# A recommendation tower whose on-chip tables are two float32r parts instead of three bfloat16 parts

### What does this kernel compute?

```python
e = jnp.stack([tbl_0[ids[:, 0]], tbl_1[ids[:, 1]], ..., tbl_25[ids[:, 25]]], axis=1)
sd = jnp.einsum('bfd,bd->bf', e, r_dense_features)
ss = jnp.einsum('bfd,bgd->bfg', e, e)
iu, ju = jnp.triu_indices(26, k=1)
z = jnp.concatenate([r_dense_features, sd, ss[:, iu, ju]], axis=1)
h = jnp.concatenate([z, r_dense_features], axis=1)        # 2048 x 607
h = jnp.maximum(h @ W_top1 + b_top1, 0.0)                 # 512
h = jnp.maximum(h @ W_top2 + b_top2, 0.0)                 # 256
y = h @ W_top3
```

### Which lines change?

The table parts and the one-hot matrices become float32r, and there are two parts instead of three. The first part is a ScalarE copy of the table, the second the difference by VectorE; the second step of ScalarE and VectorE for each table is gone. TensorE has 6 x 8 x 2 = 96 one-hot products for a tile.

```diff
--- before.py
+++ after.py
@@ -14,7 +14,7 @@
 
 
 def build(nc, io):
-    fp32, i32, bf16, fp16 = mybir.dt.float32, mybir.dt.int32, mybir.dt.bfloat16, mybir.dt.float16
+    fp32, i32, fp32r, fp16 = mybir.dt.float32, mybir.dt.int32, mybir.dt.float32r, mybir.dt.float16
     ALU = mybir.AluOpType
     ACT = mybir.ActivationFunctionType
 
@@ -133,12 +133,12 @@
         dense = sb("dense", [P, TILES * P])
         ident = sb("ident", [P, P])
         stage = sb("stage", [P, CHMAX * D])
-        parts = [sb(f"table_part{i}", [K, TABLE], bf16) for i in range(3)]
+        parts = [sb(f"table_part{i}", [K, TABLE], fp32r) for i in range(2)]
         row_of = sb("row_of", [P, CHMAX], i32)
         row_of32 = sb("row_of32", [P, CHMAX])
         hot_ids = [sb(f"hot_ids{u}", [P, HOT * P], i32) for u in range(2)]
         hot_ids16 = [sb(f"hot_ids16_{u}", [K, HOT * P], fp16) for u in range(2)]
-        onehot = [sb(f"onehot{g}", [K, onehot_columns(g)], bf16) for g in range(NH)]
+        onehot = [sb(f"onehot{g}", [K, onehot_columns(g)], fp32r) for g in range(NH)]
         feats = [sb(f"feats{u}", [P, P * PAD]) for u in range(2)]
         dots = [sb(f"dots{u}", [P, (NF - 1) * P]) for u in range(2)]
         z = [sb(f"z{u}", [P, ZC * P]) for u in range(2)]
@@ -166,8 +166,7 @@
         ids_loaded = sem("ids_loaded")
         dense_loaded = sem("dense_loaded")
         table_loaded = [sem(f"table_loaded{s}") for s in range(HOT)]
-        split = [sem(f"split{i}") for i in range(3)]
-        split_rest = sem("split_rest")
+        split = [sem(f"split{i}") for i in range(2)]
         weights_loaded = sem("weights_loaded")
         row_of_ready = sem("row_of_ready")
         ident_ready = sem("ident_ready")
@@ -431,20 +430,15 @@
 
             def split_step(s):
 
-                if s < HOT:
-                    dve.wait_ge(split[0], s + 1)
-                    dve.tensor_tensor(staged[s], staged[s], table_of(parts[0], s),
-                                      ALU.subtract).then_inc(split_rest, 1)
-                if s:
-                    dve.wait_ge(split[1], s)
-                    dve.tensor_tensor(table_of(parts[2], s - 1), staged[s - 1],
-                                      table_of(parts[1], s - 1), ALU.subtract).then_inc(split[2], 1)
+                dve.wait_ge(split[0], s + 1)
+                dve.tensor_tensor(table_of(parts[1], s), staged[s], table_of(parts[0], s).bitcast(fp32),
+                                  ALU.subtract).then_inc(split[1], 1)
 
             def tile0(u, k, t):
                 for s in range(4):
                     split_step(s)
                 empty_cold(copy, dve, 0, 0, 0, 0, 0)
-                for s in range(4, HOT + 1):
+                for s in range(4, HOT):
                     split_step(s)
                 for g in range(NH):
                     empty_hot(copy, dve, 0, 0, 0, 0, g)
@@ -551,12 +545,8 @@
 
             def split_step(s):
 
-                if s < HOT:
-                    act.wait_ge(table_loaded[s], 16 * 2)
-                    copy(table_of(parts[0], s), staged[s]).then_inc(split[0], 1)
-                if s:
-                    act.wait_ge(split_rest, s)
-                    copy(table_of(parts[1], s - 1), staged[s - 1]).then_inc(split[1], 1)
+                act.wait_ge(table_loaded[s], 16 * 2)
+                copy(table_of(parts[0], s), staged[s]).then_inc(split[0], 1)
 
             def tile0(u, k, t):
                 for u in range(2):
@@ -565,7 +555,7 @@
                     split_step(s)
                 for i in range(2):
                     empty_cold(copy, act, 1, 0, 0, 0, i)
-                for s in range(5, HOT + 1):
+                for s in range(5, HOT):
                     split_step(s)
                 for g in range(NH):
                     empty_hot(copy, act, 1, 0, 0, 0, g)
@@ -627,13 +617,13 @@
                 bank_free(b, turn)
                 for s, f in enumerate(group):
                     if isinstance(t, int) and t == 0:
-                        pe.wait_ge(split[2], hot.index(f) + 1)
+                        pe.wait_ge(split[1], hot.index(f) + 1)
                     for c in range(chunks_of[f]):
                         rows_at, hots = table_at[f] + c * D, onehot_at(g, s, c)
                         for i, part in enumerate(parts):
                             last = pe.matmul(tp[b][:, s * P:(s + 1) * P], part[:, rows_at:rows_at + D],
                                              onehot[g][:, hots:hots + P], start=c == 0 and i == 0,
-                                             stop=c == chunks_of[f] - 1 and i == 2)
+                                             stop=c == chunks_of[f] - 1 and i == 1)
                 last.then_inc(tp_ready[b], 1)
 
             def transposes(u, k, t, i):
```

### Where does the old version spend its time?

How to read it: one execution, slowest core, us unless ns; L and a number is a source line. 1 busy time by engine, 2 the same in 40 slices (tenths; PEclk the granted TensorE clock), 3 DMA queues, 4 the chain that set the end, 5 groups by cost and what they waited for, 6 DMA issues and landing times.

```text
span 437.6 us, 11157 instructions
## 1 busy us (share of the span) xinstructions
PE 378.8 (87%) x4450; PEld 372.6 (85%) x4450; DVE 229.6 (52%) x572; ACT 178.5 (41%) x322; POOL 311.1 (71%) x331
## 2 busy tenths in 40 slices
PE   0076889989989898989899898989899898988597
PEld 0065888989989898989899898989899898988596
DVE  5566534765463727465564727374655636344052
ACT  3453341444353444344452534354443434346051
POOL 5877777777777777777777777777777777777210
PEclk9998899999999999999999999999999999999889
DMA  7994221323323232323223142323223231222100
GB/s 191 284 275 102 76 72 51 93 67 81 80 53 108 53 101 56 101 59 91 66 54 106 49 107 53 98 59 98 62 73 84 54 106 49 71 57 66 31 10 10
DMA packets 29510, 36.74 MB, mean 84 GB/s; under 512 B 8983, under 2 KB 21589, under 8 KB 29364
## 3 DMA queue, kind: packets, MB, share of 16 engines
q0 software_dynamic: 10368, 21.03, 18.4%
q1 hardware_dynamic: 17108, 9.95, 9.2%
q10 hardware_dynamic: 2016, 5.51, 4.0%
HBM read 33.37 MB, written 0.01 MB: 76 GB/s over the span
## 4 chain that ended last, share of the span: by engine, by line
PE 40%; POOL 38%; issue 16%; DMA 2%; DVE 2%; ACT 0%; POOLq 0%; DVEq 0%
POOL rows L314 38%; PE tp L634 16%; PE gp L664 12%; PE h1p L676 4%; PE tp L645 3%; DMA rows<-in_tbl,idx 2%; PE h2p L686 2%; PE h1p L674 1%; DVE feats L344 1%; PE gp L785 1%; DVE onehot L383 0%; ACT feats L515 0%; DVE w1z L390 0%; PE gp L776 0%; PE h1p L686 0%
## 5 line engine op out<-in xcount | busy, mean ns | idle before, releaser
L314 POOL DMA_INDIRECT rows<-in_tbl,idx x320 | 308.0, 963 | 99.3 <-issue 96.0
L664 PE MATMUL gp<-feats 128*123 128x104 f32 x1024 | 122.9, 278 | 21.2 <-ACT feats L515 8.6
L634 PE MATMUL tp<-onehot,table_part 125*128 125x128 bf16 x2304 | 135.0, 222 | 7.0 <-issue 6.1
L634 PEld LDWEIGHTS tp<-onehot,table_part 125*128 125x128 bf16 x2304 | 133.6, 100 | 7.8 <-issue 7.8
L664 PEld LDWEIGHTS gp<-feats 128*123 128x123 f32 x1024 | 118.0, 194 | 24.3 <-issue 24.3
L515 ACT ACTIVATE dots<-gp 27x208 f32<-27x208 f32 x128 | 79.3, 620 | 86.9 <-PE gp L664 86.2
L515 ACT ACTIVATE feats<-tp 128x256 f32<-128x256 f32 (+2 forms) x87 | 56.5, 722 | 141.8 <-PE tp L634 75.1
L344 DVE COPY feats<-tp 128x256 f32<-128x256 f32 (+2 forms) x89 | 54.8, 671 | 113.2 <-PE tp L634 69.5
L335 DVE COPY dots<-gp 27x208 f32<-27x208 f32 x128 | 77.3, 604 | 62.1 <-PE gp L664 61.2
L645 PE MATMUL tp<-ident,rows 128*128 128x128 f32 x320 | 49.3, 277 | 26.4 <-DMA rows<-in_tbl,idx 24.3
L383 DVE TENSOR_SCALAR onehot<-hot_ids,row_of 125x384 bf16<-125x384 f16 x256 | 66.0, 321 | 4.7 <-ACT hot_ids L515 4.7
(11 more groups left out here) (35 smaller groups left out, 65.1 us busy)
## 6 DMA issues: line engine op xcount, KB each, us to landing
hot_ids<-in_hot_ids ACTq DMA_DIRECT2D x14, 384.0 KB
rows<-in_tbl,idx POOLq DMA_INDIRECT x320
dots<-in_tbl SPq DMA_DIRECT2D x6, 448.0 KB
dense<-in_dense_by_tile SPq DMA_DIRECT2D x1, 1024.0 KB, 12.7
hot_ids<-in_hot_ids SPq DMA_DIRECT2D x2, 384.0 KB
z<-dots SPq DMA_DIRECT2D x16, 39.0 KB
w<-in_W_top SPq DMA_DIRECT2D x1, 512.0 KB
z<-dots SPq DMA_DIRECT2D x16, 30.0 KB
```

Of the source, the lines that this page charges most:

```text
L314: pool.indirect_dma_start(rows[u][:, row_at[f] * D:(row_at[f] + 1) * D], None, io[f"tbl_{f - 1}"][:, :], bass.IndirectOffsetOnAxis(idx[u][ ...
L634: last = pe.matmul(tp[b][:, s * P:(s + 1) * P], part[:, rows_at:rows_at + D], onehot[g][:, hots:hots + P], start=c == 0 and i == 0, stop=c ...
L664: last = pe.matmul(gp[h % 2][0:P - PAD + NF, c * P:c * P + PER * (NF - 1)], feats[u][:, b * PAD:(b + PER - 1) * PAD + NF], batch[:, b:b + ...
```

### How long did it take before?

| | |
|---|---|
| time, median of 3 runs | 439.98 us (439.36 to 441.4) |
| the profiled execution | 439.46 us, its span 437.6 us |
| granted TensorE clock, mean | 0.984 |
| TensorE busy (matmul) | 378.8 us, 87% |
| VectorE busy | 229.6 us, 52% |
| ScalarE busy | 178.5 us, 41% |
| GpSimd busy | 311.1 us, 71% |

### What did the forecast say?

The prediction took GpSimd's gathers to bound the kernel, with TensorE 3.4 us behind. Fifteen tiles at 2.6 us more give 39 us, less the slack +36 to +38 us: likeliest 477 us, range 464 to 490.

### What happened to the run time?

New time over old: 1.130, so slower.

The changed kernel takes 497.5 us (median of 4 runs, 497.34 to 497.65) against 439.89 us (439.36 to 441.4) for the kernel before, run on the same chip: a ratio of 1.130, 95% interval 1.1275 to 1.1331. The profiled execution took 497.34 us, its span is 495.5 us (before 437.6 us), so the two traces differ by 57.9 us. The forecast was 477 us, 464 to 490: the direction held, the time lies 7.5 us above the range.

The account below looks back on a forecast made before the run.

Parts of the forecast that it names:

- One pass, bound by a load of 110 ns, 2.6 us more for a tile, 39 us over 15 tiles.: TensorE's one-hot products: 96 float32r products at 110 ns take 10.6 us a tile instead of 8.04 us for 144 bfloat16 ones.
- TensorE has only 3.4 us of slack, the gathers bind beyond it, so that faster products gain nothing.: Whole run: GpSimd's 320 gathers take 404 us; TensorE waits 3.44 us for the last rows, and losses beyond that count fully.
- The compares write twice the bytes and may lengthen, but VectorE is about half idle, so they count nothing.: VectorE's one-hot compares, 321 ns each, may lengthen with twice the bytes written, but were counted as nothing.
- The clock: TensorE's clock level: the prediction had no term for it and took float32r products at 110 ns throughout.
- Tile 0 is partly hidden by its table waits, and the shorter split gives a little back.: Start of the run: tile 0 left out of the 39 us for fifteen tiles, with no size of its own given.

### Why was the prediction right in direction and too low in size?

The main cause of the slowdown is the loading of four-byte weights. A float32r product needs one pass, but with 128 stationary columns it takes 111 ns, the spacing at which its weights load, while a bfloat16 product needs 55.8 ns in all. So 96 x 111 ns = 10.7 us replaces 144 x 55.8 ns = 8.04 us in each of 16 tiles. With the stationary block of 72 of the 96 products cut to 64 columns the products took 7.05 us and the kernel 441.5 us. With the moving block of the same 72 cut instead, the products took as long as uncut: 20.71 us for 96 at the lower clock level, 111 ns each at the higher. And with the same two parts in bfloat16 the kernel took 440.1 us, like the kernel before.

The forecast of 477 us was 20.5 us too low because three steps of its sum failed. It had no term for TensorE's clock, it put the longer compares at nothing, and it took tile 0 as partly hidden by its waits. Step by step:

- *One pass, bound by a load of 110 ns, 2.6 us more for a tile, 39 us over 15 tiles.* Right: 2.65 us, 39.8 us. It had been read from float32 rows, above all from the last layer, where products with one moving column were still 110 ns apart. The Trainium skill, "TensorE: Matmul & The Clock Gate", section on LDWEIGHTS, has a load take columns / 1.2 ns, 107 ns for 128 columns; the 111 ns at the higher clock level agree. Its section on Fast Weight Load, which the prediction had named, calls that mode no win for fp32; the 210 ns of a float32r load record against 100 ns of a bfloat16 one fit that.
- *TensorE has only 3.4 us of slack, the gathers bind beyond it, so that faster products gain nothing.* Right: with 96 bfloat16 products for a tile, 2.7 us less work in each, the time was 440.1 us and the waits for gathered rows grew from 24.3 to 45.5 us. But what the end gave back was 6.4 us, not 3.4 us: the 3.44 us wait for the last gather went, and the last 64 records of dot products took 7.10 us instead of 10.09 us. Before, the clock stood at 0.50 at their start, behind that wait; after, it was 1.00.
- *The compares write twice the bytes and may lengthen, but VectorE is about half idle, so they count nothing.* Wrong. They went from 321 to 414 ns. VectorE makes them between its copies of the features, and the dot products wait for the last of those copies, so the wait grew from 1.30 to 2.15 us in every second tile. With the compares writing bfloat16 again the kernel was about 5 us faster and that wait was 1.30 us. The busy share of the whole run, 50%, hides that VectorE is nearly full in just this stretch: between the last product and the dot products (227.1 to 235.2 us) it worked 7.2 of 8.1 us, and in the same place of the kernel before 6.2 of 7.0 us.
- *The clock*: the prediction took the products at the spacing of the higher level throughout and had no term for it. This is the largest miss. The products of tile 2 took 20.7 us instead of 10.7 us, 10 us more, and the dot products behind them 1.5 us more until the clock rose. With extra products filling the idle time ahead of them the 96 took 10.74 us in the one trace, and an execution that kept the full clock came at 484.9 us. The Trainium skill, "TensorE: Matmul & The Clock Gate", section "What's actually happening", says that the gate follows how busy the array has been. The trace agrees in that the clock fell behind a stretch in which TensorE had worked 4.49 of 7 us. But idle time is not all of it: behind 2.4 us of idle time at this place the kernel before kept its clock, while the changed kernel with bfloat16 compares, idle for just as long, lost it within the float32r products. And these products, bound by their weight loads and 100% busy by the record, did not bring it back in 20 us.
- *Tile 0 is partly hidden by its table waits, and the shorter split gives a little back.* Wrong in size. The first products did start 0.7 us earlier, but all 96 ran at the lower clock level, 218 ns each: 20.6 us, and the 3.84 us of waiting that the kernel before had between its two groups was gone. Up to the products of tile 1 the changed kernel was 6.8 us behind. Extra matmuls ahead of them raised the clock but did not help (497.5 us), since it fell again behind the wait for the tables.

Put together: 39.8 us of products, 6.8 us at the start, 11.5 us of clock in tile 2 and in the dot products behind it, 6.3 us of longer waits (0.85 in tile 1, 0.3 around its dot products, 5.2 in the steady stretch), less 6.4 us at the end, is 58.0 us against 57.9 us measured.

What stays open: how the idle time and the load-bound products share in the fall of the clock. Filling the idle time kept the clock in some executions and not in others. With 64 moving columns the clock fell within the products, with no idle time directly ahead of them. Why one execution of the same kernel keeps it and another does not is not known, nor how much of the 6.8 us at the start the clock has, since the tables' arrival also holds tile 0.

### What carries over to other kernels?

Count a chain of small products in loads as well as in columns: with 128 stationary and 128 moving columns, the change from two-byte to four-byte operands doubled the price of each product (55.8 to 111 ns), and a third fewer of them did not pay. Before an engine is written off as half idle, look at the stretch between the two waits where the added work will stand. And a stretch of load-bound products can run at the lower clock level from start to end although TensorE shows as busy throughout, so that its price in a trace has two values (here 10.7 and 20.7 us).

### What did the hardware show that was not expected?

- Float32r products of 128 moving columns neither brought the clock up in tile 0 (20.6 us at 218 ns) nor in tile 2 (20.7 us at a granted 0.50), though with the clock up they kept it up in the steady tiles (1.00). Float32 dot products brought it up some 3 us after they began.
- With 64 moving columns in 72 of 96 products the same load-bound stretch lost the clock in every tile from tile 1 on, with no idle time directly ahead of it: mean clock 0.795, 593.8 us (one run). Less work for the array made the kernel 96 us slower.
- The kernel before, too, runs the start of its last dot products at 0.50 (412.4 to 416 us), behind the 3.44 us wait for gathered rows.
